# A transposed adjacency taken as an input instead of built on the chip, with packed weights and early pair loads

**Profiler page.** The page is one execution under the profiler, slowest core; times in us unless marked ns, Lnnn a source line. Parts: engine busy times, 40 slices in busy tenths (PEclk is TensorE's granted clock), DMA queues, the critical chain, the costliest instruction groups (busy, mean ns, idle before and its releaser), DMA issues. The chain is left out here.

```text
span 4192.9 us, 53989 instructions
## 1 busy us (share of the span) xinstructions
PE 3161.5 (75%) x18163; PEld 2528.1 (60%) x18163; DVE 3097.9 (74%) x5415; ACT 2100.9 (50%) x3636; POOL 441.2 (11%) x283
## 2 busy tenths in 40 slices
PE   5996566667979858889999768877677477777575
PEld 4982222226867638889999446666565366556464
DVE  4765888882134459978888579988884899999894
ACT  3556555542010036668788455555453455655452
POOL 2000355550000000000000001110110010110010
PEclk7997898898989979999999989999899689889798
DMA  4970000004534336678888011111110011111111
GB/s 162 411 311 0 0 0 0 0 0 185 238 130 163 131 130 229 241 268 286 297 299 275 17 49 66 66 66 66 50 66 33 33 66 50 50 66 50 49 50 33
DMA packets 54060, 490.78 MB, mean 117 GB/s; under 512 B 9736, under 2 KB 16654, under 8 KB 27566
## 3 DMA queue, kind: packets, MB, share of 16 engines
q1 hardware_dynamic: 47008, 442.71, 28.7%
q10 hardware_dynamic: 6800, 45.04, 2.7%
HBM read 416.08 MB, written 71.64 MB: 116 GB/s over the span
## 5 line engine op out<-in xcount | busy, mean ns | idle before, releaser
L1427 PE MATMUL topp_ps<-ident,topp_E 128*128 128x128 f32 x1352 | 230.1, 333 | 295.5 <-DVE topp_rm L1775 293.1
L1427 PEld LDWEIGHTS topp_ps<-ident,topp_E 128*128 128x128 f32 x1352 | 199.7, 175 | 321.7 <-DVE topp_rm L1775 295.8
L1303 ACT ACTIVATE heads_PT<-heads_ps 128x512 f32<-128x512 f32 (+1 forms) x546 | 309.7, 567 | 119.3 <-PE heads_ps L1317 105.0
L1503 ACT ACTIVATE topp_PT<-topp_ps 128x512 f32<-128x512 f32 (+1 forms) x364 | 206.4, 567 | 322.4 <-PE topp_ps L1427 315.1
L832 PE MATMUL scan_y<-HT,ident 128*128 128x416 f32 x512 | 226.5, 567 | 133.0 <-POOL HT L848 127.7
L848 POOL TENSOR_TENSOR HT<-scan_H,scan_cs 128x832 f32<-128x832 f32 x128 | 254.3, 1986 | 612.1 <-DVE scan_H L894 612.1
L1407 PE MATMUL topp_mix<-topp_AT,SWl 128*128 128x256 f32 x1352 | 316.0, 393 | 1.4 <-DMA topp_AT<-adjT 1.4
L1317 PE MATMUL heads_ps<-ident,heads_L 128*128 128x128 f32 x2028 | 249.8, 283 | 82.5 <-DVE heads_L L1265 81.5
L1326 PE MATMUL heads_acc<-SW,heads_PT 128*128 128x128 f32 x2704 | 310.5, 275 | 0.0
L1326 PEld LDWEIGHTS heads_acc<-SW,heads_PT 128*128 128x128 f32 x2704 | 306.2, 192 | 0.0
L1239 DVE CUSTOM_DVE_ANT_0 heads_L<-heads_M,EP 128x3328 f32<-128x3328 bf16 x78 | 282.7, 3625 | 30.5 <-DMA heads_M<-masks 17.3
(11 more groups left out here) (391 smaller groups left out, 6482.5 us busy)
## 6 DMA issues: line engine op xcount, KB each, us to landing
topp_AT<-adjT SPq DMA_DIRECT2D x52, 1664.0 KB, 6.5
heads_row<-in_adj SPq DMA_DIRECT2D x27, 1663.5 KB, 8.1
adjT<-gcn_AT ACTq DMA_DIRECT2D x13, 3328.0 KB, 16.4
gcn_AT<-adjT SPq DMA_DIRECT2D x13, 3328.0 KB, 10.5
gat_AT<-adjT SPq DMA_DIRECT2D x13, 3328.0 KB, 10.5
heads_M<-masks SPq DMA_DIRECT2D x52, 832.0 KB, 6.4
gcn_row<-in_adj SPq DMA_DIRECT2D x25, 1663.5 KB, 13.6
XT<-in_adj SPq DMA_DIRECT2D x24, 1663.5 KB, 7.9
```

The lines of the kernel that those rows point to most:

```text
L1303: signal(a, a.activation(PT[:, 4 * g:4 * g + n, :], ps[:, g, 0:n * P].rearrange("p (t w) -> p t w", w=P), ACT.Copy), s_ev, 7 * w + g + 1)
L1427: op = pe.transpose(ps[:, g % 3, r * P:(r + 1) * P], E[:, b, q, j * P:(j + 1) * P], k.ident[:])
```

**Timings so far.**

| what | value |
|---|---|
| median of 3 runs | 4197.45 us (4194.86 to 4202.59) |
| profiled execution | 4194.63 us, its span 4192.9 us |
| PE busy | 3161.5 us (75%) |
| DVE busy | 3097.9 us (74%) |
| ACT busy | 2100.9 us (50%) |
| granted TensorE clock, mean | 0.898 |
| DMA moved | 490.78 MB |
| HBM read / written | 416.08 MB / 71.64 MB |

**Reference program.**

```python
def L0(h, adj): h = relu(adj @ h @ gcn_w + gcn_b); h = layernorm(h) * ln_g + ln_b; return mamba(h)   # scan over the nodes
def L1(h, adj):
    A_hat = adj + eye(N); d = sum(A_hat, axis=1) ** -0.5
    return relu((d[:, None] * A_hat * d[None, :]) @ (h @ W.T))
def L2(h, adj):
    dn = diag(adj); A = adj - diagonal(dn)
    # node GRU on A @ h; three attention heads, each with (A > 0) @ hW and (A < 0) @ hW
    # and a masked softmax over the rows of A; a second GRU
def L3(h, adj):
    R = (adj + eye(N)) / rowsum          # two steps: Xf = R @ Xf, Xa = top_p_attention(Xa) @ Xa
for L in (L0, L1, L2, L3): x = x + L(relu(layernorm(x)), adj)
```

**Modification.** The inputs are laid out ahead of the launch: `x` by features and padded, `adj` padded to 3328 x 3328 (by row blocks, and once more transposed in pairs as `adjT`), the weights already transposed and packed into 9 tensors. The result leaves the kernel by features. The first pass reads `adjT` and takes the row sums from it (a VectorE sum over the 26 blocks, then a 1-column matmul); the minimum moves to the third pass. `gcn1` no longer adds the identity to the block in place but multiplies by `ident` in two more narrow products per pair. The first two pairs of each pass are loaded in an earlier stage. The loops over pairs are unrolled, and the diagonal selectors of GpSimd move from `setup` into the first pass.

```diff
 def setup(nc, k, d):
-            sp.dma_start(xr[:, 0:full, :], x[0:full * P, :].rearrange("(t p) d -> p t d", p=P)).then_inc(s_x, 16)
...
+            for half in range(2):
+                cols = slice(half * NP // 2, (half + 1) * NP // 2)
+                sp.dma_start(k.XT[:, cols], d["x"][:, cols]).then_inc(s_x, 16)
+            for c in range(2):
+                load_pair(sp, k, d["adjT"], c, 0)
+            sp.wait_ge(s_x, 32)
...
+            for out, name in ((k.gcnw, "gcnw"), (k.vec, "vec"), (k.win, "win"), (k.early, "early"), (k.wdt, "wdt"), (k.wt, "wt"),
+                              (k.gat, "gat"), (k.wl, "wl"), (k.ws, "ws")):
+                a.dma_start(dst, d[name]).then_inc(k.s_w, 16)
...
+def load_pair(eng, k, adjT, c, turn):
+    eng.dma_start(k.AT[:, c % 2], adjT[c]).then_inc(k.s_at[c % 2], 16)
...
+def first_pass(nc, k, adjT, gcnb):
+            for c in range(2, NPC):                        # sync
+                sp.wait_ge(s_acc, c - 1)
+                sp.wait_ge(s_dn, c - 1)
+                load_pair(sp, k, adjT, c, 0)
...
+            for c in range(NPC):                           # tensor
+                pe.wait_ge(k.s_at[b], landed(c, 0))
+                if c > 1:
+                    pe.wait_ge(s_out, c - 1)
                 for j in range(T):
-                    op = pe.matmul(acc[:], k.SW[:, j, :], AT[:, b, j, :], start=j == 0, stop=j == T - 1)
+                    op = pe.matmul(acc[:, b, :PW], k.SW[:, j, :], k.AT[:, b, j, :], start=j == 0, stop=j == T - 1)
...
-                            op = pe.transpose(ps[:, g, q * P:(q + 1) * P], row[:, 2 * b + r, j * P:(j + 1) * P], k.ident[:])
...
+                v.tensor_reduce(colsum[:, b, :], k.AT[:, b].rearrange("p t w -> p w t"), AX, ALU.add).then_inc(s_sum, 1)
...
+def second_pass(nc, k, adjT, DB):
+                for r in range(2):
+                    op = pe.matmul(acc[:, b, r * P:(r + 1) * P], k.SW[:, 2 * c + r, :], k.ident[:], start=False, stop=r == 1)
...
+def third_pass(nc, k, adjT, signs):
+                sp.wait_ge(s_acc, c - 1)                   # sync
+                sp.wait_ge(s_mask[0], c - 1)
+                sp.wait_ge(s_mask[1], c - 1)
+                sp.wait_ge(s_least, c - 1)
+                load_pair(sp, k, adjT, c, 2)
...
+                v.tensor_reduce(least[:, c:c + 1], k.AT[:, b].rearrange("p t w -> p (t w)"), AX, ALU.min).then_inc(s_least, 1)
...
 def finish(nc, k, out):
-            signal(v, v.tensor_tensor(k.XT[:], k.XT[:], k.HT[:], ALU.add), s, 1)
-    to_rows(nc, k, "outrows", k.XT, k.SW)
+            for half in range(2):
+                cols = slice(half * H, (half + 1) * H)
+                v.tensor_tensor(k.XT[:, cols], k.XT[:, cols], k.HT[:, cols], ALU.add).then_inc(s_sum, 1)
+                sp.dma_start(out[:, half * H:(half + 1) * H], k.XT[:, half * H:(half + 1) * H]).then_inc(s_st, 16)
```

More of the change, by code:

```diff
@@ L100, in loop, with signal_at @@
         self.base, self.n = base, n + rounds * per
[L103 to L115, removed]
+def signal_at(eng, op, sem, value):
+    op.then_inc(sem, 1)
+    eng.wait_ge(sem, value)
 def signal(eng, op, sem, value):
@@ L227, in _ @@
             a.wait_ge(s_rs, NCH)
+            if weights:
+                a.wait_ge(weights, 16 * 9)
+                apart(a)
+                a.activation(k.alog[:], k.alog[:], ACT.Exp).then_inc(s_alog, 1)
+                a.wait_ge(s_alog, 1)
+        if beside:
+            st.block.sync(beside)
 def by_tiles(nc, name, emit, place, width=P, scale=None, factor=1.0, beside=None):
@@ L387, in _ @@
[L387 to L390, removed]
+            for out, name in ((k.gcnw, "gcnw"), (k.vec, "vec"), (k.win, "win"), (k.early, "early"), (k.wdt, "wdt"), (k.wt, "wt"),
+                              (k.gat, "gat"), (k.wl, "wl"), (k.ws, "ws")):
+                dst = k.wl[:, 0:NW - LATE, :] if name == "wl" else out[:]
+                a.dma_start(dst, d[name]).then_inc(k.s_w, 16)
@@ L402, in _ @@
                                 pattern=[[-1, P]], channel_multiplier=1))
[L404 to L446, removed]
@@ new lines, in selectors @@
+def selectors(nc, k, g, s_sel):
+    own = Counter(g, s_sel)
+    own(g.memset(k.gsel[:], 0.0))
+    own(g.memset(k.sel[:], 0.0))
+    for part in range(3):
+        own(g.affine_select(out=k.sel[:], in_=k.sel[:], compare_op=ALU.not_equal, fill=1.0,
+                            base=-2 * DS * part, pattern=[[-1, 2 * DS], [0, P]], channel_multiplier=1))
+        for s in range(2):
+            for row in (SIGNS * s, SIGNS * (1 - s) + 1):
+                own(g.affine_select(out=k.gsel[:, s], in_=k.gsel[:, s], compare_op=ALU.not_equal, fill=1.0,
+                                    base=-2 * HEADS * part - row, pattern=[[-2, HEADS], [0, P]], channel_multiplier=1))
@@ L483, in over_odd @@
     body(count - 1, 0, count // 2)
-def adjacency_and_gcn(nc, k, adj, adjT):
-    with stage(nc, "gcn") as st:
-        row = st.sb("row", [P, 4, NP])
-        AT = st.sb("AT", [P, 2, T, PW])
-        junk = k.HT
-        pick = st.sb("pick", [P, P])
-        ps, acc = st.ps("ps", [P, 7, BANK]), st.ps("acc", [P, PW])
-        s_pad, s_own = st.sem("pad"), st.sem("own")
-        s_row, s_deg, s_min = st.sems("row", 4), st.sem("deg"), st.sem("min")
-        s_tr, s_ev = st.sems("tr", 7), st.sems("ev", 7)
-        s_acc, s_agg, s_dn, s_store = st.sem("acc"), st.sem("agg"), st.sem("dn"), st.sems("store", 2)
+def load_pair(eng, k, adjT, c, turn):
+    eng.dma_start(k.AT[:, c % 2], adjT[c]).then_inc(k.s_at[c % 2], 16)
@@ new lines, in landed, with _ @@
+def landed(c, turn):
+    return 16 * (turn * ((NPC + 1 - c % 2) // 2) + c // 2 + 1)
+def first_pass(nc, k, adjT, gcnb):
+    with stage(nc, "gcn0") as st:
+        colsum, pick = st.sb("colsum", [P, 2, PW]), st.sb("pick", [P, P])
+        root, half = st.sb("root", [P, T]), st.sb("half", [DA, P])
+        acc, dg, small = st.ps("acc", [P, 2, BANK]), st.ps("dg", [P, T]), st.ps("small", [P, 3, P])
+        s_acc, s_out, s_sum, s_deg, s_own, s_dn = (st.sem(w) for w in ("acc", "out", "sum", "deg", "own", "dn"))
+        s_sel, s_small, s_copy, s_all, s_root = (st.sem(w) for w in ("sel", "small", "copy", "all", "root"))
+        @st.block.gpsimd
+        def _(g):
+            selectors(nc, k, g, s_sel)
@@ L499, in _ @@
         @st.block.sync
         def _(sp):
-            opens(sp, s_row)
-            sp.wait_ge(s_pad, 2)
-            def body(c, b, h):
-                for r in range(2):
-                    u, buf = 2 * c + r, 2 * b + r
-                    if not (isinstance(c, int) and c < 2):
-                        sp.wait_ge(s_tr[6], u - 2)
-                        apart(sp)
-                        sp.wait_ge(s_deg, u - 2)
-                        sp.wait_ge(s_min, u - 2)
-                    load_rows(sp, row[:, buf], adj, u, s_row[buf])
@@ L513, in _, with degrees @@
-            over_odd(sp, NPC, body)
-        @st.block.gpsimd
-        def _(g):
-            opens(g, s_pad)
-            g.memset(row[:, :, N:NP], 0.0).then_inc(s_pad, 1)
+            for c in range(2, NPC):
+                sp.wait_ge(s_acc, c - 1)
+                sp.wait_ge(s_dn, c - 1)
+                load_pair(sp, k, adjT, c, 0)
         @st.block.tensor
         def _(pe):
-            opens(pe, s_tr, s_acc)
-            def product(c, b):
-                for g, _n in GROUPS:
-                    pe.wait_ge(s_ev[g], 2 * c + 3)
-                pe.wait_ge(s_agg, c + 1)
+            def degrees(c):
+                pe.wait_ge(s_sum, c + 1)
+                for r in range(2):
+                    op = pe.matmul(dg[:, 2 * c + r:2 * c + r + 1], colsum[:, c % 2, r * P:(r + 1) * P], k.ones[:, 0:1], start=True, stop=True)
+                op.then_inc(s_deg, 1)
@@ new lines, in _ @@
+                if c == 1:
+                    pe.matmul(small[0:DA, 0, :], k.ws[:, 1, 0:DA], k.ws[:, 2, :], start=True, stop=True).then_inc(s_small, 1)
+                if c == 2:
+                    pe.wait_ge(s_copy, 1)
+                    pe.matmul(small[:, 1, :], k.ws[:, 0, :], half[:], start=True, stop=True).then_inc(s_small, 1)
+                if c == 3:
+                    pe.wait_ge(s_copy, 2)
+                    for h in range(HEADS):
+                        op = pe.matmul(small[:, 2, 2 * h:2 * h + 2], k.wt[:, AT_GAT + h, :], k.gata[:, h, :], start=True, stop=True)
+                    op.then_inc(s_small, 1)
@@ L573, in _ @@
-            over_odd(v, NPC, body, own, 2)
+            own(v.tensor_scalar(k.alog[:], k.alog[:], -1.0, None, ALU.mult))
+            for e in range(2):
+                i, h = (VCOL[f"L2_gnn_{('edge', 'node')[e]}_b{x}h"] for x in "ih")
+                own(v.tensor_tensor(k.vec[:, i:i + 2], k.vec[:, i:i + 2], k.vec[:, h:h + 2], ALU.add))
+            for part in range(3):
+                own(v.tensor_copy(k.wbc[:, :, part * 2 * DS:(part + 1) * 2 * DS], k.wxp[:, :, DR:DR + 2 * DS]))
+            for c in range(NPC):
+                b = c % 2
+                v.wait_ge(k.s_at[b], landed(c, 0))
```

(233 more changed lines are left out.)

291 lines of the change are left out of this document (44 added, 247 removed).

**Predicted.** It took TensorE, transposing each block before multiplying, to bound the first pass, with the stages around it strictly serial. Savings of 31 + 90 + 12 + 12 + 11 + 1 = 157 us gave about 4040 us, 8 times in 10 between 4003 and 4082.

**After the run.** Change in run time: -3.4%.

The kernel became faster: 4053.48 us median (4050.91 to 4055.24, 4 runs) against 4197.36 us (4194.86 to 4202.59, 4 runs), a ratio of 0.9656 with a 95% interval of 0.9644 to 0.9668. The forecast was 4040 us with a range of 4003 to 4082. The profiled span is 4049.0 us, 143.9 us under that of before.

A forecast was written before the change was run, and what follows sets the result against it.

The forecast's parts named there:

- Start-up: Before the first layer norm: with x by features it needs only x and two constants, about 10 us instead of 41.67, -31.
- First pass: From first row load to next norm: 243 us becomes about 153, -90, with column sums of about 7.3 us per pair under TensorE's 11.5.
- Second pass: -12 in all: 12 us off the first load's wait; 14.5 us idle goes, offset by narrow matmuls (about 6) and tight loads.
- Third pass: -12: about 11 of the 12.11 us opening wait goes; the added minimum, 7.2 us per pair, cancels the looser mask wait.
- Tail: At the kernel's end: the transposes to rows (4.91 us), their stage and the three-part store go, -11.
- The risk named for a slower kernel: First pass: strided sum 4 times slower, 29 us per pair; pass about 380 us, kernel about 4265; slower by over 0.2%: 0.03.

**Why the prediction was right, and the two steps that it sized wrong.**

The main cause of the gain is that the first pass no longer transposes on TensorE. Its stretch fell from 242.6 to 170.6 us, 72 of the 143.9 us of the span. With the 52 transposes of each pair put back alone, and nothing copied or stored, it rose to 228.9 us and the kernel to 4111.3 us, TensorE being busy 226.7 us of it, about as long as before (226.5). With only the store removed from the kernel before, nothing moved (242.8 us). The store still had to go: a write of its size put back alone in the changed kernel cost 37 us, because the transfers, at a busy share of 1.00 and 421 GB/s, then need 16.2 us a pair where the changed kernel takes 12.

Point by point:

- **The first pass is bound by TensorE's transposes, and what stages save comes off the end one for one.** Right. The stretches that the change does not touch took the same time: 2719.9 us from the end of the third pass to the final addition in both kernels. The forecast did not weigh the write, though. That the first pass could fall this far rests on the change having removed the write as well.
- **Start-up: with `x` arriving by features the first norm begins at about 10 us instead of 41.67.** Right: 8.33 us. Before, VectorE's first work on the weights waited until 20.4 us, and its copies of transposed `x` and weights out of PSUM ran from 25.7 to 41.2 us; all of that is gone. It is the second largest part of the gain, read from the trace and not tried apart. The norm and projection behind it took 1.2 us longer, which was not forecast; ScalarE waits 1.37 us there for the last packed weight.
- **First pass: about 153 us, TensorE's products alone.** This step failed: 170.6. It sized the column sum from the minimum, 3.62 us for 3328 elements, and took 7.3 us for twice as many. The sum runs over the 26 blocks, each step 1 KB away, and took 11.57 us, 1.74 ns an element against 1.06. Reading 26 neighbours instead took 7.09 us and brought the stretch to 162.4 us and the kernel to 4045.6. The Trainium skill, "SBUF — State Buffer", section "Door 1: The DMA port swizzle", says that an access that moves on to another 16-byte line each time pays a penalty; the two sums agree with that in direction and measure it here as 1.6 times.
- **What the same step overlooked.** GpSimd's selectors, constant masks that it builds once, had moved beside VectorE's first small operations. Three copies that took 0.89 us took 7.13, the first reload went out late, and TensorE stood 9.69 us. Begun after the second pair, the selectors left the copies at 0.66 us and the stretch at 167.0. The Trainium skill, "SBUF — State Buffer", section "Who interferes with whom", says that a VectorE copy can take the pair of ports that it shares with GpSimd, and that whichever of the two comes first then holds the pair for its whole instruction. The trace agrees: the copies end at 47.3 us with GpSimd's select (47.25). The long reduction under the same selectors took 11.76 us, close to the 11.57 without. The trace of before already held a warning: VectorE's tiny operation on 128x32 took 3.71 us there and ended with the select beside it, at 24.1 us.

```profile
20.28 3.83 POOL L407 TENSOR_SCALAR_AFFINE_SELECT sel<-sel 96x4096 bf16<-96x4096 bf16 x1
20.44 3.71 DVE L422 TENSOR_SCALAR alog<-alog 128x32 f32<-128x32 f32 x1 [19.18 <-ACT alog L390]
```

- **Both mended together** gave 155.7 us and 4040.2 us. So these two terms hold nearly all of the miss in the first pass, and some 3 us of it are the clock: after a wait for a load it stood at 0.50, the 1.2 GHz level, and returned to 1.00, the 2.4 GHz level, only during the next product.
- **Second pass: -12, from a first load that is already there and from TensorE's waits between products.** Right in size: -10.2. The first product follows the stage's border by 0.94 us, and TensorE's other waits are nearly gone (1.1 us in all, where it was 14.5). The narrow products by the identity, forecast to give back about 6 us, have 7.9 us of durations but overlap their neighbours: TensorE's busy time in the pass rose only from 150.3 to 152.5 us, while the granted clock rose from 0.96 to 1.00.
- **Third pass: -12, the opening wait gone, and the added minimum taking back what a looser wait for the masks frees.** The first half was right, the second failed: -20.0. The first product starts 0.7 us after the pass opens where it was 12.25. But the steady part gained instead of breaking even: from the first product to the start of the last took 222.3 us instead of 236.6, of which 1.45 us are the first product itself, 11.49 us instead of 12.94. The added minimum took back 5.7 us at the end only, where the last one runs after the last product. That the looser wait frees the rest, and that the reload chain through the minimum sets the pace of the later pairs, about 19 us each, while the first three run at TensorE's 17.2, is read from the trace and was not tried apart. The first and last products, before and then after:

```profile
1199.44 12.94 PE L969 MATMUL gat_acc<-gat_AT,SW 128*128 128x256 f32 x52 [13.25 <-DVE gat_AT L990]
...
1435.99 11.49 PE L969 MATMUL gat_acc<-gat_AT,SW 128*128 128x256 f32 x52 [2.39 <-DVE gat_AT L990]
```

```profile
1073.84 11.49 PE L875 MATMUL gat_acc<-AT,SW 128*128 128x256 f32 x52 [1.65 <-DVE AT L896]
...
1296.17 11.49 PE L875 MATMUL gat_acc<-AT,SW 128*128 128x256 f32 x52 [1.25 <-DVE AT L896]
```

- **Tail: -11, because the transposes of the result to rows and their stage go.** Right: -9.8.

The errors of +18 in the first pass and -8 in the third partly cancelled, so that the total missed by 13.5 us. That cancelling was luck: the total was better than its parts.

The risk named for a slower kernel was this same stride, at 4 times the cost. It was real, at 1.6 times, and that was enough to touch TensorE's pace. In the later part of the pass the sums start 12.15 us apart, seven of these steps from 110.80 to 195.87 us. TensorE's own pace, with the lighter sum and the later selectors, was 11.67 us a pair. So in the changed kernel TensorE waited 0.4 to 0.7 us for the load before four of the last six pairs, since a buffer is reloaded only when its sum is done.

**What to carry to other kernels.**

When two resources stand near the same height, taking load from one shows nothing. Here the write was free while the transposes were there, and worth 37 us once they were gone. Find the second limit before sizing what the first one's removal gives, and take its rate from a stretch where it is itself the limit: 421 GB/s, not the 366 GB/s at which the transfers were waiting for others.

Price a reduction by the order in which it reads as well as by its count of elements. And when work of GpSimd is moved off a start-up, look at what small VectorE operations it lands beside, and whether a first transfer hangs on them.

**What was not expected of the hardware.**

- A DMA busy share of 0.90 and 366 GB/s was no bound at all; half of the bytes removed moved nothing. The bound showed at 1.00 and 421 GB/s.
- A sum over a stride of 1 KB ran at 1.74 ns an element, over neighbours at 1.06, both f32 and both 6656 in, 256 out.
- A wait of TensorE for 3.86 us cost 2.8 us more in the product after it (14.30 against 11.49 us), through the clock. A wait of 1.30 us was already followed by a product of 13.18 us.
- Small VectorE operations beside GpSimd took many times their own time (three copies 7.13 against 0.66 us, one pick of the diagonal 3.42 against 0.29), while the large reduction took 2% longer at most. But not beside every GpSimd operation: in the kernel before, the same three copies took 0.89 us beside selects of 0.6 us each.
